# Unread transposes on TensorE in the last element's chain and ahead of the experts' first rows

## The edit

`idle` takes a destination. Ahead of each wait of the last element's steps in the last call, TensorE makes some transposes of the identity into `s1[0]`, a PSUM bank whose last reader is through by then: 2 ahead of each of the 16 heads' scores, 5 ahead of `turn`, 11 ahead of `out_T`, 7 ahead of `wo`, 34 ahead of `final_T`, 5 ahead of `router` and 12 ahead of `rank`. At the start of the second part's TensorE stream it makes 105 into `down_bank[1]`, ahead of the first `turn`. No engine reads what they write, and no other engine's stream is touched.

```diff
+WARM_HEAD, WARM_TURN, WARM_OUT_T, WARM_WO, WARM_FINAL_T, WARM_ROUTER, WARM_RANK, WARM_EXPERTS = 2, 5, 11, 7, 34, 5, 12, 105
...
-            def idle(turns):
+            def idle(turns, dst=pv):
 
                 for _ in range(turns):
-                    pe.transpose(pv[:, 0:P], ident[:], ident[:])
+                    pe.transpose(dst[:, 0:P], ident[:], ident[:])
+
+            def idle_at_end(lane, turns):
+
+                if lane == B - 1:
+                    pe.wait_ge(s1_free, NCALL * H)
+                    idle(turns, s1[0])
...
+                if n == NCALL - 1:
+                    idle_at_end(lane, WARM_HEAD)
                 wait_past(pe, probs_ready, exps_done(n, hd - len(s2)))
...
+                if n == NCALL - 1:
+                    idle_at_end(lane, WARM_TURN)
                 pe.wait_ge(u_ready, 2 * n + 2)
...
+                if c == CALLS - 1:
+                    idle_at_end(lane, WARM_OUT_T)
                 pe.wait_ge(o_ready, nth("turn", lane, c))
...
+                if c == CALLS - 1:
+                    idle_at_end(lane, WARM_WO)
                 pe.wait_ge(oT_ready, nth("out_T", lane, c))
...
+                idle_at_end(lane, WARM_FINAL_T)
                 wait_norm(pe, lane, stage)
...
+                idle_at_end(lane, WARM_ROUTER)
                 pe.wait_ge(final_T_ready, nth("final_T", lane, stage))
...
+                idle_at_end(lane, WARM_RANK)
                 pe.wait_ge(both_ready, nth("router", lane, stage))
...
+            for _ in range(WARM_EXPERTS):
+                pe.transpose(down_bank[1][:, 0:P], ident[:], ident[:])
             turn(0, 0, 1)
             up(0, 0, range(0, 2))
```

## What the kernel has to compute

```python
# layer 0: pre-norm
x = x + attn(LN1(x), LN1(x), causal=True)
x = x + attn(LN2(x), ctx, causal=False)
x = x + relu(LN3(x) @ w1 + b1) @ w2 + b2
# layer 1: post-norm
x = LN1(x + attn(x, x, causal=True))
x = LN2(x + attn(x, ctx, causal=False))
router_weights = softmax(x @ router_w + router_b)
topw, topi = top_k(router_weights, 2); topw = softmax(topw)
eo = gelu(x @ e_w1[e] + e_b1[e]) @ e_w2[e] + e_b2[e]   # all e
x = LN3(x + sum over the two chosen e of topw * eo)
```

## Baseline

| what | value |
|---|---|
| median of three executions | 1278.37 us (1276.76 to 1280.55) |
| profiled execution | 1274.6 us, its span 1272.8 us |
| PE busy | 1107.4 us, 87% |
| DVE, ACT, POOL busy | 66%, 54%, 44% |
| mean granted clock of PE | 0.948 |

### One profiled run, no edit

One profiled execution on the slowest core, in us unless ns is written; L12 is line 12 of the kernel. 1 busy time (PEld: TensorE's weight loads), 2 busy tenths in 40 slices (PEclk: granted clock), 3 DMA queues, 4 the chain that ended last, 5 costly groups with the idle time before them and its releaser, 6 DMA issues. The chain is left out here.

```text
span 1272.8 us, 26559 instructions
## 1 busy us (share of the span) xinstructions
PE 1107.4 (87%) x9056; PEld 911.7 (72%) x9056; DVE 836.6 (66%) x1782; ACT 685.6 (54%) x1445; POOL 561.3 (44%) x805
## 2 busy tenths in 40 slices
PE   8789999999999999999999998877289999989840
PEld 7567677778877888877777666544289998989840
DVE  2666667775555444355676777642479999999945
ACT  4355555665555554445566655644176666656522
POOL 4355555322221113345674554433436565656544
PEclk9899999999999999999999989977589999999985
DMA  7666657573333233446575754405477676767663
GB/s 162 99 134 125 95 81 97 85 126 59 51 49 49 39 36 51 84 59 93 119 104 74 106 91 81 77 26 184 148 231 221 195 226 195 236 192 223 208 159 114
DMA packets 106707, 152.20 MB, mean 120 GB/s; under 512 B 19440, under 2 KB 91376, under 8 KB 99824
## 3 DMA queue, kind: packets, MB, share of 16 engines
q1 hardware_dynamic: 98112, 140.09, 50.5%
q0 software_dynamic: 8352, 10.80, 4.4%
q10 hardware_dynamic: 144, 0.02, 0.0%
HBM read 78.39 MB, written 21.62 MB: 79 GB/s over the span
## 5 line engine op out<-in xcount | busy, mean ns | idle before, releaser
L862 ACT ACTIVATE probs<-s 128x384 f32<-128x384 f32 (+1 forms) x512 | 267.8, 541 | 195.2 <-PE s L680 181.8
L932 DVE TENSOR_REDUCE neg_max<-s 128x2 f32<-128x512 f32 x256 | 169.6, 689 | 95.4 <-PE s L657 89.2
L930 DVE TENSOR_REDUCE neg_blocks<-s 128x3 f32<-128x384 f32 x256 | 135.9, 556 | 120.2 <-PE s L654 112.8
L680 PE MATMUL s<-q_stack,k_stack 98*128 98x256 bf16 (+1 forms) x1024 | 175.6, 262 | 14.4 <-ACT probs L862 11.9
L545 POOL TENSOR_SCALAR_AFFINE_SELECT probs<-probs 128x256 f32<-128x256 f32 x256 | 103.1, 411 | 188.1 <-ACT probs L862 187.0
L1284 PE MATMUL moe<-rows_hi,e_w_hi 128*128 128x256 f32 x368 | 106.1, 288 | 25.1 <-DVE rows_lo L1395 25.1
L680 PEld LDWEIGHTS s<-q_stack,k_stack 98*128 98x128 bf16 x1024 | 90.1, 99 | 41.4 <-ACT probs L862 24.4
L699 PE MATMUL pv<-probs,v 128*32 128x256 f32 (+1 forms) x2048 | 115.2, 367 | 2.7 <-POOL probs L545 2.3
L1399 DVE TENSOR_TENSOR e_hidden_lo<-e_hidden,e_hidden_hi 128x512 fp32r<-128x512 f32 x92 | 108.0, 1173 | 10.7 <-ACT e_hidden_hi L1353 10.7
L657 PE MATMUL s<-k_stack,q_stack 96*128 96x256 bf16 x512 | 98.1, 276 | 12.8 <-DVE neg_max L932 11.2
L1284 PE MATMUL moe<-e_w_hi,e_hidden_hi 128*128 128x256 f32 x368 | 104.6, 284 | 1.6 <-DVE e_w_lo L1391 1.6
(11 more groups left out here) (197 smaller groups left out, 2588.9 us busy)
## 6 DMA issues: line engine op xcount, KB each, us to landing
w<-in_expert_w SPq DMA_DIRECT2D x26, 1024.0 KB, 5.4
k_stack<-k_part SPq DMA_DIRECT2D x192, 128.0 KB, 4.1
q_stack<-q_part SPq DMA_DIRECT2D x192, 128.0 KB, 5.8
e_w<-in_expert_w SPq DMA_DIRECT2D x24, 1024.0 KB, 5.3
rows<-slots_x SPq DMA_DIRECT2D x25, 256.0 KB, 2.9
slots_x<-filler SPq DMA_DIRECT2D x8, 518.0 KB, 3.8
cT<-in_context SPq DMA_DIRECT2D x16, 256.0 KB, 4.8
e_b<-in_expert_b SPq DMA_DIRECT2D x24, 128.0 KB, 3.9
```

Source lines behind the costliest of these rows:

```text
L680: last = pe.matmul(dst[:, kt * S:kt * S + S - q0], k[:, kt * P:(kt + 1) * P], q[:, q0:S], start=True, stop=True)
L862: act.activation(probs[hd][:, 0:width], s2[hd % 2][:, 0:width], ACT.Exp, scale=SCALE).then_inc(probs_ready, 1)
L930: dve.tensor_reduce(neg_blocks[:, :, hd], src[:, 0:3 * P].rearrange("p (b s) -> p b s", b=3), AX_X, ALU.max, negate=True).then_inc(s1_free, 1)
L932: dve.tensor_reduce(neg_max[:, :, hd], src[:].rearrange("p (t s) -> p t s", t=TILES), AX_X, ALU.max, negate=True).then_inc(s1_free, 1)
```

## Expected

Around the seam of the two parts PE was taken to be short of clock, not work time, as it waits for other engines. 1278.4 - 3.6 (first part) + 6.0 (second part) = 1280.8 us, range 1272.5 to 1286.

## Measured

The kernel now needs 0.68% more time.

The changed kernel is slower. Its median is 1284.42 us (1281.7 to 1285.34, eight executions) against 1275.06 us for the kernel before in the same comparison (1270.34 to 1280.55, eight executions). The medians lie 9.4 us apart. The ratio, estimated from all executions, is 1.0068, with a 95% interval of 1.0043 to 1.0093: about 8.7 us lost, 5.5 to 11.9. The profiled execution took 1284.9 us, its span 1283.1 us. PE's mean granted clock went up, from 0.948 to 0.956, and the time went up with it.

A forecast was written before the change was run, and what follows sets the result against it.

The forecast's parts named there:

- PE can't use the 14 us wait: Start of second part: engines meet there after the scatter, at 918.24; the rows land 3.4 us later, so most is unusable.
- The stated way to the other side: Second part: PE enters when its own stream ends, 14 us before the rows; the 105 cost nothing, time 1271.8 us.
- What the 105 take and give back: Start of second part: 12.5 us of transposes turn the first rows 9 us late; warm clock returns 3; net 6 lost.
- The first part gives 3.6 us: Last element's chain: kept-up clock returns 1.8 us in projection, about 0.9 in router, about 0.9 in both transpose sets.

## Afterwards

### Why the prediction held in its direction, and where its sum was off

**The outcome and its cause.** The change made the kernel slower by 0.68% (0.43 to 0.93%): 1284.42 us against 1275.06. The forecast was 1280.8 us, 2.4 above the kernel before, with slower as the likeliest of three outcomes, at 0.38 against 0.35 for a time within 0.3%. The main cause of the loss is the 105 transposes at the start of the second part. With them alone and none in the first part the kernel took 1283.94 us against 1277.82 for the kernel before, a ratio of 1.0055 (1.0033 to 1.0077). With them alone taken away it took 1276.29, a ratio of 0.9991 (0.9974 to 1.0008).

**PE can't use the 14 us wait: held.** The prediction said that the 14.08 us of idle time ahead of the experts' first transposes lie mostly before the point where the engines meet, since ScalarE's first work there, which needs no data of the part, waits for PE's sequencer too. In the changed kernel the 105 began at 920.40 us, 0.04 after SyncE issued the load of the rows, which without them are turned 3.5 us later. TensorE finishes what it was given before it takes the rows: they were turned at 934.32, 13.96 us after the issue. The Trainium skill (PSUM — Partial Sum Buffer, section Engine vs sequencer instructions) says that matmuls start and complete in program order; this trace agrees, with the rows turned as the 14.08 us of transposes end. The stated way to the other side, PE getting into the second part as soon as its own stream ends, is thereby refuted, and so are the 1271.8 us it would have given. Sixteen transposes in the same place ended as the rows landed, the turn came 3.48 us after the issue, and the ratio was 0.9993 (0.9971 to 1.0014): what cost time is that the 105 run past the landing.

**What the 105 take and give back: terms mis-sized.** Forecast: 12.5 us for them, so 9 late, and 3 given back by the clock, 6 net. Measured: 14.08 us in the changed kernel and 13.55 with them alone, so 10.5 and 10.0 late. The forecast took 6 us for the first 40, as at the program's start, and an estimated 0.1 us for each of the rest. At the program's start the pace had risen after some 2 us (11 counted from 2 to 4 us, 17 from 4 to 6); at the start of the second part the first 5 us ran at the granted clock of 0.50. At full clock one takes 0.114 us (34 in 3.87), not 0.1. Given back were 2.4 us, from the turn of the rows to the first tile's shares (18.72 to 16.32 us); the experts' first 24 products alone went from 5.29 to 2.83 us. Net 8.1 in the traces of the changed kernel.

**The first part gives 3.6 us: the step that failed.** The prediction said that a higher clock gives back 3.6 us in the last element's chain. The pieces came nearly as forecast, some 3.4 us in all: the last element's projection went from 3.78 to 1.99 us, its router from 1.87 to 1.06, its final transposes from 1.11 to 0.66, those ahead of the projection from 1.00 to 0.66. But the stretch from this element's maxima to its sum of the slots shrank only from 64.39 to 63.87 us, 0.5 in all. The forecast counted what the clock gives and not what the transposes take. There are three such costs. The 32 between the heads' scores were left out of the sum; without them the stretch up to the last weighing took 41.66 us in place of 43.66, so they cost 2.0 us, and the weighing itself stayed at 3.64 us either way. The 5 ahead of `turn` took 1.1 us in a wait of 0.5, and `turn` began 4.83 us after the weighing did in place of 4.36: 0.5 us. The 12 ahead of `rank` delayed what VectorE saw of the ranks: 1.14 us after the end of its preceding sum with them, 0.42 in the run that had only the transposes ahead of `out_T`, `wo`, `final_T` and `router`. These costs of some 3.2 us all but cancel the 3.4. In that last run the part of the stretch that holds its transposes, from the last weighing to the sum of the slots, took 19.17 us, 3.4 less than in the kernel before; its time was 1274.31 us against 1275.71, a ratio of 0.9984 (0.9962 to 1.0006).

**Why those 3.4 us don't show in the time.** The clock in this chain isn't the same in every execution of an unchanged first part. With no transposes in it, the stretch from the last weighing to the sum of the slots took 22.54, 23.14 and 20.51 us in three profiled executions; in the last of them the projection ran in 1.97 us by itself, and against it the 3.4 us shrink to 1.3. The forecast treated one execution's low clock as the kernel's. The times of single executions point the same way. Of 31 of the kernel before, the 17 with a mean granted clock of 0.941 to 0.945 took 1274.7 to 1281.3 us and the 5 with 0.950 or 0.951 took 1271.1 to 1272.3. With all of the first part's transposes and none in the second, all ten lay at 0.950 to 0.953 and took 1274.5 to 1278.4: the clock varies less, but the time is that of neither group. How much of this spread comes from this chain wasn't measured; the stretch ahead of it also moved, by 4.0 us between the seven traces.

**The sum.** -3.6 + 6.0 = +2.4 was forecast; -0.4 + 8.1 = +7.7 is what the traces give from the maxima on, and 8.7 (5.5 to 11.9) what the times give. So the change costs more than three times the forecast: the first part's term is 3.2 us too good and the second part's 2.1 too small, and both misses go the same way. The measured time lies inside the stated range of 1272.5 to 1286, near its upper end. Luck has a share in how near the forecast time comes: it starts from 1278.4 us, the median of three executions, where eight have 1275.06, and that brings it to 3.6 us of the measured time although the difference is off by 6.3. The range would also have held a kernel that nothing had changed.

### What to carry to other kernels

An idle gap in an engine's row isn't yet room for filler. Ask where in the gap the engine can start, and look for another engine's first instruction that needs no data: if it starts late too, the gap is a meeting of the engines, and only what follows it can be filled. Size filler by the slow clock when it starts there (16 transposes ran 3.65 us, 105 ran 14), put it only into waits that outlast it (34 in a wait of 4.39 us cost nothing that the trace shows, 5 at half clock in a wait of 0.5 cost 0.5), and count what it takes beside what the clock returns. Trace more than one execution of the kernel before, if the gain is to come from a clock that may be high by itself.

### What the runs showed that was not expected

Transposes alone lifted the clock. From 920.40 on TensorE did nothing but the 105, and the granted clock went from 0.51 in the microsecond up to 925.40 to 1.00 in the next, with 11 transposes counted in a microsecond in place of 7. The Trainium skill (TensorE: Matmul & The Clock Gate, Part 4: PE-mode transpose) says that the full clock doesn't engage for transpose mode; for the float32 transposes of this kernel the trace shows otherwise, and the measurement decides.

The ranks reached VectorE late after the 12 transposes. PE's records put the last rank matmul of the changed kernel at 908.66 with 0.19 us, so its end at 908.85, and VectorE took the result only at 909.65; in the kernel before it did so 0.05 us after the recorded end. With the 12, VectorE waited 0.81, 0.88 and 0.86 us in the three profiled executions, without them at most 0.25 in the other four. What holds it up was not found; the ends of matmuls are modelled in the profile, so PE may have been behind its records.

The pause between the parts took the clock back however high it had been. The changed kernel had 1.00 up to 911, 0.87 in the next microsecond and 0.50 from 912 until the 105 began, PE being idle from 908.85; with the first part's transposes alone the experts' first four transposes took 1.12 us, as in the kernel before.
